# First convolution tap on ScalarE, two buffers for the first scan chunk, and weight casts issued during the attention heads

### Which function is being tuned?

```python
x = x + L0_attn(layernorm(x))     # normalised latent attention, 16 heads, linear in the keys
x = x + L0_ffn(layernorm(x))      # shared SwiGLU (1024 -> 2048 -> 1024) and 8 hash-routed experts
x = x + L1_attn(layernorm(x))     # two Mamba scans, forward and over the reversed sequence
x = x + L1_ffn(layernorm(x))      # int8 matmul: rows of x and columns of rhs scaled by absmax

def _mamba(h, Win, Wconv, bconv, Wx, Wdt, bdt, Alog, Dp, Wout):
    x, z = split(h @ Win, 2)
    xp = pad(x, 3 rows in front)
    x = silu(sum(xp[:, k:k + L, :] * Wconv[:, k] for k in range(4)) + bconv)
    dbc = x @ Wx
    dt = softplus(dbc[..., :32] @ Wdt + bdt)
    h_t = exp(dt_t * A) * h_(t-1) + dt_t * B_t * x_t          # 16 states per feature
    y = (sum_n h_t * C_t + Dp * x) * silu(z)
    return y @ Wout
```

### Which lines change?

- The 34 casts to `wmsc` are issued in the heads, five behind the transfers of each head pair from the second on, no longer behind the load of `W2E`.
- The first two `WIN` strips get a place of their own and are loaded when the experts end; strips 2 to 7 are no longer issued behind the wait for the stores of `XA`.
- In the norm, every second `HT` tile is made by DVE, ahead of the `XA` tiles.
- The int8 quantisation of `rhs` runs beside expert tiles 20 to 27, where it ran beside 24 to 31.
- Chunk 0 has a second `XZB` (over `SPL` and `SPR`) and a second `XC` (over `H0`, `H1`); ACT evicts tile dt + 1 before it applies SiLU to tile dt.
- In chunks 1 to 3 ACT makes the last tap's product straight from PSUM into `XC`; DVE adds the other three.
- Some semaphores are shared, and the row statistics go through one helper; the instructions are the same.

```diff
@@ heads_gpsimd
                 for oa, ia in fsc_jobs[hp * 4:(hp + 1) * 4]:
                     g.dma_start(out=oa, in_=ia).then_inc(fsc_done, 16)
+                if hp >= 1:
+                    for oa, ia in wsc_jobs[(hp - 1) * 5:hp * 5]:
+                        g.dma_start(out=oa, in_=ia).then_inc(wsc_done, 16)
@@ ffn_gpsimd
-            for oa, ia in wsc_jobs:
-                g.dma_start(out=oa, in_=ia).then_inc(wsc_done, 16)
@@ ffn_vector
-                if n >= 24:
-                    rhs_quantize(n - 24)
+                if 20 <= n < 28:
+                    rhs_quantize(n - 20)
@@ mnorm_sync
+            y.wait_ge(ey_mm, 32)
+            y.wait_ge(wsc_done, 16 * len(wsc_jobs))
+            for dt in range(2):
+                y.dma_start(out=WIN[dt][:], in_=dram(WSC[0], dt * 131072, [[1024, 128], [128, 8], [1, 128]])).then_inc(win_in[dt], 16)
@@ mnorm_scalar
-            for n in range(8):
+            for n in range(0, 8, 2):
                 h_tile(n)
             s.wait_ge(mlg_in, 32)
             for n in range(8):
-                h_tile(8 + n)
+                if n % 2 == 0:
+                    h_tile(8 + n)
                 h_evict(n)
@@ mnorm_vector
+            for n in range(1, 16, 2):
+                k = MORDER[n]
+                v.tensor_scalar(HT[n][:], xt(k), RS2[:, k:k + 1], NM2[:, k:k + 1], ALU.mult, ALU.add).then_inc(hv_ok, 1)
             for n, k in enumerate(MORDER):
@@ scan_sync
-            y.wait_ge(wsc_done, 16 * len(wsc_jobs))
             y.wait_ge(hln_ok, 16)
-            for i in range(3):
-                y.wait_ge(xa_out[i], 16 * (6 if i == 0 else 5))
...
-            for dt in range(KT):
+            for dt in range(2, KT):
                 load_win("x", 0, dt)
+            for i in range(3):
+                y.wait_ge(xa_out[i], 16 * (6 if i == 0 else 5))
@@ scan_scalar, x_evict
-                if i >= 1:
-                    s.wait_ge(cv_op, 4 * i)
+                xzb = XZBS[dt % 2] if c == 0 else XZB
+                if c == 0 and i >= 2:
+                    s.wait_ge(cv_op, cv_before(i - 1))
+                elif c >= 1:
+                    s.wait_ge(cv_op, cv_before(i))
...
+                if c >= 1:
+                    s.wait_ge(xs_ok, i)
+                    s.activation(XC[:], src[:, :], AF.Identity, scale=WCV[c // 2][:, dt * 4 + 3:dt * 4 + 4]).then_inc(xc_s, 1)
@@ scan_scalar
+            x_evict(0, 0)
             for dt in range(KT):
-                x_evict(0, dt)
+                if dt + 1 < KT:
+                    x_evict(0, dt + 1)
                 x_silu(0, dt)
@@ scan_vector, conv
-                v.tensor_scalar(XC[:], XZB[:, 3:3 + L], w[:, dt * 4 + 3:dt * 4 + 4], None, ALU.mult).then_inc(cv_op, 1)
+                if c == 0:
+                    v.tensor_scalar(xc[:], xzb[:, 3:3 + L], w[:, dt * 4 + 3:dt * 4 + 4], None, ALU.mult).then_inc(cv_op, 1)
+                else:
+                    v.wait_ge(xc_s, i - 7)
                 for k in range(3):
-                    v.wait_ge(cv_op, 4 * i + k + 1)
-                    v.scalar_tensor_tensor(XC[:], XZB[:, k:k + L], w[:, dt * 4 + k:dt * 4 + k + 1], XC[:],
+                    if c == 0 or k >= 1:
+                        v.wait_ge(cv_op, cv_before(i) + k + (1 if c == 0 else 0))
+                    v.scalar_tensor_tensor(xc[:], xzb[:, k:k + L], w[:, dt * 4 + k:dt * 4 + k + 1], xc[:],
                                            ALU.mult, ALU.add).then_inc(cv_op, 1)
```

More of the change, by code:

```diff
@@ L186, in build_program @@
         WXB = M.tile("WXB", KT * 64, BF16)
+        WIN = [M.tile(f"WIN{i}", KT * 128, BF16) for i in range(2)]
         par_end = M.top
@@ L208, in build_program @@
         HC = [M.tile(f"HC{i}", L, BF16) for i in range(3)]
+        h_at = M.top
         H = [M.tile(f"H{i}", L, BF16) for i in range(4)]
+        spl_at = M.top
         SPL = M.tile("SPL", L, F32)
@@ L214, in build_program @@
         ZT = M.tile("ZT", L, BF16)
-        WIN = [M.tile(f"WIN{i}", KT * 128, BF16) for i in range(2)]
         XL = [M.tile(f"XL{i}", L, F32) for i in range(2)]
@@ L223, in build_program @@
         CARRY = M.tile("CARRY", KT * N, BF16)
+        EX = Map(nc, spl_at, M.top)
+        XZBS = [XZB, EX.tile("XZB2", L + 4, F32)]
+        EX = Map(nc, h_at, M.top)
+        XCS = [XC, EX.tile("XC2", L, F32)]
         M.top = x_at
@@ L245, in blk, with row_stats @@
             return buf[:, kt * w + c0: kt * w + c0 + n]
+        bn_v = sem("bn_v")
+        bn_count = [0]
+        def row_stats(v, x, bn, mv, done):
+            v.bn_stats(bn[:, 0:6], x[:, 0:512]).then_inc(bn_v, 1)
+            v.bn_stats(bn[:, 6:12], x[:, 512:1024]).then_inc(bn_v, 1)
+            bn_count[0] += 2
+            v.wait_ge(bn_v, bn_count[0])
+            v.bn_aggr(mv, bn[:]).then_inc(done, 1)
         eye_in = sem("eye_in")
@@ L284, in build_program @@
         at_in = sem("at_in")
-        wphi_zero = sem("wphi_zero")
         bphi_ok = sem("bphi_ok")
-        lx_st = sem("lx_st")
         lx_mv = sem("lx_mv")
@@ L294, in build_program @@
         z_ad = sem("z_ad")
-        z_st = sem("z_st")
         z_mv = sem("z_mv")
@@ L316, in latent_gpsimd @@
                             allow_slow_non_contiguous=True).then_inc(at_in, 16)
-            g.wait_ge(wphi_zero, 1)
+            g.wait_ge(consts, 2)
             for h in range(2):
@@ L322, in latent_vector @@
         def latent_vector(v):
-            v.memset(WPHIF[:], 0.0).then_inc(wphi_zero, 1)
+            v.memset(WPHIF[:], 0.0).then_inc(consts, 1)
             def x_stats(k):
@@ L328, in x_stats @@
                     v.wait_ge(lx_mv, k - 3)
[L329 to L332, removed]
+                row_stats(v, xt(k), BNS[k % 2], MVA[:, 2 * k:2 * k + 2], lx_mv)
             def x_apply(k):
@@ L348, in z_add @@
                 v.wait_ge(z_ad, k + 1)
[L349 to L352, removed]
+                row_stats(v, ZN[k % 8], BNS[2 + k % 2], MVB[:, 2 * k:2 * k + 2], z_mv)
             def z_apply(k):
@@ L787, in build_program @@
         wo_ev = sem("wo_ev")
-        ly_st = sem("ly_st")
         ly_mv = sem("ly_mv")
@@ L856, in attnout_vector @@
                 v.wait_ge(wo_ev, k + 1)
[L857 to L860, removed]
+                row_stats(v, xt(k), BNS[k % 2], MVA[:, 2 * k:2 * k + 2], ly_mv)
                 if k >= 1:
@@ L882, in build_program @@
         rm_v = sem("rm_v")
-        rt_mm = sem("rt_mm")
         rs_v = sem("rs_v")
@@ L890, in build_program @@
         rs_out = sem("rs_out")
-        mx_st = sem("mx_st")
         mx_mv = sem("mx_mv")
@@ L1031, in ffn_tensor @@
                         mm = t.transpose(P2[3][:, jt * 128:(jt + 1) * 128], RMX[:, jt * 128:(jt + 1) * 128], EYEF[:])
-                    mm.then_inc(rt_mm, 1)
+                    mm.then_inc(rr_mm, 1)
                 t.wait_ge(w2_in[e % 2], 16 * (e // 2 + 1))
@@ L1071, in ffn_scalar @@
                 if e in (4, 5):
-                    s.wait_ge(rr_mm, e - 3)
+                    s.wait_ge(rr_mm, e - 2)
                     s.copy((RSREP0 if e == 4 else RIREP)[:], P2[3][:, :]).then_inc(rr_s, 1)
@@ L1116, in rhs_scale @@
             def rhs_scale():
-                v.wait_ge(rt_mm, 1)
+                v.wait_ge(rr_mm, 1)
                 v.reduce_max(MSC[:, 0:8], P2[3].rearrange("p (a b) -> p a b", a=8), axis=AX).then_inc(rs_v, 1)
@@ L1127, in rhs_quantize @@
                 v.wait_ge(rr_s, 2)
-                v.wait_ge(rr_mm, 2)
+                v.wait_ge(rr_mm, 3)
                 if kt >= 1:
@@ L1149, in ffn_vector @@
                     b = BNS[stat % 4]
[L1150 to L1153, removed]
+                    row_stats(v, xt(tile), b, MVB[:, 2 * tile:2 * tile + 2], mx_mv)
                     stat += 1
@@ L1158, in ffn_vector @@
                     rhs_scale()
-                if n >= 24:
-                    rhs_quantize(n - 24)
+                if 20 <= n < 28:
+                    rhs_quantize(n - 20)
         mlg_in = sem("mlg_in")
+        win_in = [sem(f"win_in{i}") for i in range(2)]
         mn_s = sem("mn_s")
@@ L1169, in build_program @@
         ht_ok = sem("ht_ok")
+        hv_ok = sem("hv_ok")
         ht_mm = sem("ht_mm")
@@ L1235, in mnorm_vector @@
             v.wait_ge(xt_v, len(UPD))
+            v.wait_ge(mn_v, 3)
+            v.wait_ge(rs_out, 16)
+            for i in range(2):
+                v.wait_ge(qr_out[i], 16 * 4)
+            for n in range(1, 16, 2):
+                k = MORDER[n]
+                v.tensor_scalar(HT[n][:], xt(k), RS2[:, k:k + 1], NM2[:, k:k + 1], ALU.mult, ALU.add).then_inc(hv_ok, 1)
             for n, k in enumerate(MORDER):
@@ L1244, in mnorm_tensor @@
                 half, kt = divmod(n, KT)
-                t.wait_ge(ht_ok, 8 * (half + 1))
+                t.wait_ge(ht_ok, 4 * (half + 1))
+                t.wait_ge(hv_ok, 4 * (half + 1))
                 if n < 4:
@@ L1266, in build_program @@
         zeros_ok = sem("zeros_ok")
-        win_in = [sem(f"win_in{i}") for i in range(2)]
```

(44 more changed lines are left out.)

### What did one profiled run look like?

One profiled execution on the slowest core, in us unless ns is written; L12 is line 12 of the kernel. 1 busy time (PEld: TensorE's weight loads), 2 busy tenths in 40 slices (PEclk: granted clock), 3 DMA queues, 4 the chain that ended last, 5 costly groups with the idle time before them and its releaser, 6 DMA issues.

```text
span 3253.8 us, 40908 instructions; the slowest of 8 cores (3226.8 to 3253.8 us)
## 1 busy us (share of the span) xinstructions
PE 2198.2 (68%) x12592; PEld 1101.9 (34%) x12592; DVE 2422.0 (74%) x2189; ACT 1686.2 (52%) x2478; POOL 1257.1 (39%) x682
## 2 busy tenths in 40 slices
PE   5777776978899996434665665566665565766656
PEld 2333333433344443212333333233333233333323
DVE  6877776623232425369999988999989999999958
ACT  2576765322122122534665795555965569756533
POOL 1111100101000001015665777566676667787810
PEclk9999998989899998666877788778787878877878
DMA  6442422599333995620000022000130001110062
GB/s 147 43 46 25 45 23 42 85 187 154 104 115 91 194 169 123 216 76 4 14 14 14 32 52 48 13 14 10 59 75 14 14 12 59 40 26 4 4 193 85
DMA packets 184723, 218.39 MB, mean 67 GB/s; under 512 B 112608, under 2 KB 114848, under 8 KB 182400
## 3 DMA queue, kind: packets, MB, share of 16 engines
q0 software_dynamic: 121904, 84.54, 19.6%
q1 hardware_dynamic: 62608, 131.24, 12.7%
HBM read 246.55 MB, written 55.57 MB: 93 GB/s over the span
## 4 chain that ended last, share of the span: by engine, by line
DVE 32%; PE 29%; issue 17%; ACT 9%; DMA 7%; POOL 4%; DVEq 1%; SPq 1%; ACTq 0%; POOLq 0%
DVE H L1800 12%; DVE XC L1767 4%; POOL HC L1379 4%; PE PS L1009 4%; PE PS L1024 3%; PE PS L994 3%; PE PS L1041 3%; DMA SW3H<-wfsc 3%; PE PS L997 3%; PE PS L1487 3%; DMA x_spill<-XL 3%; ACT DA L1690 2%; ACT DIAG L1666 2%; PE PS L536 2%; PE PS L1558 2%
## 5 line engine op out<-in xcount | busy, mean ns | idle before, releaser
L1379 POOL TENSOR_TENSOR HC<-H,CREP 128x1024 bf16<-128x1024 bf16 x512 | 1110.2, 2188 | 551.8 <-DVE H L1800 349.4
L1558 PE MATMUL PS<-DIAG,UT 128*128 128x128 bf16 x4096 | 389.0, 251 | 475.0 <-DVE H L1800 470.6
L1690 ACT ACTIVATE DA<-DT,ACOL 128x1024 bf16<-128x1024 bf16 x512 | 578.0, 1144 | 192.8 <-DVE H L1800 192.1
L1800 DVE TENSOR_TENSOR_SCAN H<-DA,CARRY,PS 128x1024 bf16<-128x1024 bf16 x256 | 581.6, 2326 | 41.9 <-POOL HC L1379 18.6
L1800 DVE TENSOR_TENSOR_SCAN H<-DA,ZEROB,PS 128x1024 bf16<-128x1024 bf16 x256 | 583.7, 2327 | 29.4 <-POOL HC L1379 9.5
L1558 PEld LDWEIGHTS PS<-DIAG,UT 128*128 128x128 bf16 x4096 | 317.4, 114 | 719.8 <-issue 700.1
L1568 PE MATMUL PS<-HC,EYEB 128*128 128x512 bf16 x1024 | 379.1, 459 | 110.5 <-DVE XS L1811 66.3
L1487 PE MATMUL PS<-HLN,WIN 128*128 128x512 bf16 x1024 | 306.6, 441 | 62.8 <-ACT SPR L1676 23.4
L1087 DVE SCALAR_TENSOR_TENSOR XTM<-PS,XTM 128x1024 f32<-128x1024 f32 x48 | 58.7, 1222 | 236.7 <-PE PS L1041 138.6
L536 PE MATMUL PS<-ZLN,WHD 128*128 128x512 bf16 x768 | 191.6, 397 | 3.9 <-ACT HH L636 2.7
L1060 ACT ACTIVATE H1B<-PS,FB 128x512 f32<-128x512 f32 x64 | 44.0, 688 | 289.8 <-PE PS L997 289.7
(11 more groups left out here) (232 smaller groups left out, 3634.9 us busy)
## 6 DMA issues: line engine op xcount, KB each, us to landing
W1E<-L_ffn_w POOLq DMA_DIRECT2D x8, 2048.0 KB, 25.4
SW1H<-wfsc SPq DMA_DIRECT2D x64, 256.0 KB, 5.4
SW3H<-wfsc SPq DMA_DIRECT2D x64, 256.0 KB, 5.5
W2E<-L_ffn_w POOLq DMA_DIRECT2D x8, 2048.0 KB, 30.3
WIN<-wmsc SPq DMA_DIRECT2D x64, 256.0 KB, 2.6
CREP<-bc_rows SPq DMA_DIRECT2D x16, 1024.0 KB, 4.7
XTM<-x_in SPq DMA_DIRECT2D x8, 1024.0 KB, 14.6
wfsc<-L_ffn_sw POOLq DMA_DIRECT2D x32, 256.0 KB, 10.8
```

What stands on the lines that cost most here:

```text
L1379: g.tensor_mul(HC[m % 3][:], H[m % 4][:], CREP[:, n * L:(n + 1) * L]).then_inc(hc_p, 1)
L1558: mm = t.matmul(P2[m % 2][:, b * 128:(b + 1) * 128], UT[u % 2][:, b * 128:(b + 1) * 128], DIAG[:, o:o + 128], start=True, stop=True)
L1690: s.activation(DA[m % 4][:], DT[u % 2][:], AF.Exp, scale=ACOL[c // 2][:, dt * N + n:dt * N + n + 1]).then_inc(da_ok, 1)
L1800: v.tensor_tensor_scan(H[m % 4][:], DA[m % 4][:], P2[m % 2][:, :], ZEROB[:, 0:1] if c % 2 == 0 else CARRY[:, k:k + 1], ALU.mult, ALU.add). ...
```

### What were the times without the change?

| what | before |
|---|---|
| time, median of 3 runs | 3263.71 us |
| profiled execution, its own time | 3255.38 us |
| span of its slowest core (core 4) | 3253.8 us |
| spans of the 8 cores | 3226.8 to 3253.8 us |
| DVE busy | 2422.0 us (74%) |
| PE busy | 2198.2 us (68%) |
| ACT busy | 1686.2 us (52%) |
| POOL busy | 1257.1 us (39%) |
| chain that ended last: DVE, PE, issue, ACT, DMA, POOL | 32%, 29%, 17%, 9%, 7%, 4% |

### Faster or slower?

Change in run time: -3.0%.

The changed kernel takes 3162.97 us (median); the kernel before took 3259.67 us beside it. The ratio is 0.9703, with a 95% interval from 0.967 to 0.9735: 97 us, or 3.0%, faster. The slowest core of the profiled execution has a span of 3164.0 us (before 3253.8), and the spans of the eight cores now lie between 3149.2 and 3164.0 us (before 3226.8 to 3253.8).

What follows compares the result with a forecast made beforehand. The prediction gave each place its own bound: transfers in SwiGLU's first two quarters, DVE in chunks 1 to 3. Gains of about 43, 20, 17 and 25 us sum to 105, giving 3158 us, between 3110 and 3200.

Steps and rivals of the forecast that it cites:

- four gains: SwiGLU, ahead of the scans, chunk 0 and chunks 1 to 3: about 43, 20, 17 and 25 us, together 105 us.
- The casts: SwiGLU's first two quarters, bound by transfers: moving the casts removes at most 62 us, counted at about 43 us.
- the heads had room for the casts: Heads: the DMA share of only 0.32 leaves room for the moved casts, so nothing was added there.
- The danger that the forecast named: Heads: weights late behind five casts, 30 us in each of seven pairs, 210 us, about 3370 us; slower given chance 0.03.
- Ahead of the scans: Norm: earlier quantising frees DVE and SP's queue, spills and stores start earlier, first WIN strips already there: about 20 us.
- Chunk 0's second buffers: Chunk 0: second buffers hide each tile's 2.41 us wait for ACT's copy over eight tiles: about 17 us.
- ACT's tap in the later chunks: Chunks 1 to 3, DVE-bound: first tap leaves DVE, part of its POOL wait moves on; 25 of at most 46 us.

### Why was the prediction right, and where its terms were off?

The forecast was 3158 us, between 3110 and 3200, from four gains that add up to 105 us. The kernel took 3162.97 us, 97 us less than before, and each gain is there. Undoing one part at a time raises the ratio to the kernel before from 0.9703 to 0.98 (casts), 0.9794 (the part ahead of the scans), 0.9755 (chunk 0's buffers) and 0.9741 (ACT's tap). In us of 3259.67 these are about 32, 30, 17 and 12, which sum to 91 of the 97. The small ones have intervals as wide as themselves and rest on the traces.

The main cause of the measured gain is that transfers and buffers stopped holding up the stages ahead of the scans. On core 4 these stages gave 44.5 (SwiGLU), 22.5 (experts and norm) and 26.7 us (chunk 0), and the scans, with half of the span, gave 11.2.

- The casts, forecast at 43 us: all of the second quarter's 32 us, a third of the first's 30. On core 4 the first quarter, up to its first product with SW2, went from 87.4 to 77.0 us and the second from 90.2 to 57.9, which is 42.8 us, as forecast. But core 4 was the core with the longest SwiGLU before (409.0 us, the others 384.5 to 402.3), and all eight now take 363.5 to 367.5. The kernel as a whole lost 30 us when the casts were put behind W2E again. The term was read from the slowest core's worst stage, and the time is set by whichever core is last over all its stages.
- That the heads had room for the casts was right: their DMA share went from 0.32 to 0.56, and the casts put back behind W2E shortened the heads by at most 2 us on core 4. The danger that the forecast named, head weights that come late and cost 210 us, did not come about.
- Ahead of the scans, forecast at 20 us with the strips: the mechanism was right and the size too small. Experts and norm gave 22.5 us and the strips about 9: with the whole part ahead of the scans undone chunk 0 took 50.7 us, against 41.8. SP's queue works in the order of its program: with the quantisation late, each spill stood behind the waits for the rows of rhs_q. With the quantisation alone put back the kernel took 3190.94 us. The shared HT tiles, also part of the change, made no difference with the quantisation late (25.9 us lost with them, 24.8 without); they were not taken out alone.
- Chunk 0's second buffers, forecast at 17 us: 18.7 us in the trace when they were taken away, and 2.41 us of waiting per tile back again.
- ACT's tap in the later chunks is the term that was mis-sized: it was counted at 25 us of at most 46. The scans got 4.1 to 11.2 us shorter on the eight cores, and 4.5 to 16.3 longer again with this tap alone put back. The forecast had the mechanism (part of the wait for POOL moves on) and took too small a part. All of it moved: on core 4 a later convolution, from its first tap's start to its last one's end, took 7.48 us before, 6.79 in the changed kernel and 7.46 with the tap put back on DVE, and 0.69 is about the tap's own 0.75. At the first convolution of chunk 2, one of the two longest, the tap put back took 6.08 us behind POOL and the other three 4.06; with the tap on ACT these three took 9.39. Over the span the first tap's busy time fell by 42.2 us, while the other taps' rose by 28.3 and DT's by 15.2, so that DVE was busy in the scans for 1562.55 us before and 1563.11 after. When DVE was made to wait for POOL before each later convolution, the taps fell from 1.966 to 1.284 us each, and 88.5 us of idle time with POOL as releaser stood in front of them: what the taps had paid is the wait for POOL's products, whichever tap comes first. DT, which adds two inputs in SBUF, was due while a product ran in 23 of its 32 times, before in 17, and ended 1.08 us behind that product. Why it meets POOL more often now is not shown, nor why DVE's idle time in the scans fell from 92.05 to 80.30 us, which is where core 4's 11.2 us come from.

The Trainium skill has this in "SBUF — State Buffer", section "Who interferes with whom": VectorE and GpSimd share one pair of SBUF ports, and a VectorE instruction with two SBUF inputs contends with a GpSimd instruction that reads SBUF. The trace agrees: taps with XZB and XC as inputs take 4.06 us for three while POOL rests and up to 9.39 while it works. The three taps left on DVE are such instructions. The tap that moved has one such input, so that sentence does not speak of it, but it was held up too, for 6.08 us at the longest.

The forecast sum held partly because errors cancelled: about 13 us too much for the casts and 14 for the tap, 11 too little ahead of the scans.

### What carries over to other kernels?

A queue that issues transfers in program order is a shared resource like an engine: look at what its waits hold back, and move early the work whose result the queue waits for. Before an operation is taken off an engine that waits for another one, see whether the wait belongs to the operation or to the moment; if the next operation needs the same thing, only the operation's own time is won. And a stage's loss read from the slowest core can be larger than what the kernel gets back (43 us read here, 30 got): compare that stage over all cores.

### What was not expected of the hardware?

DVE's wait for POOL is nearly always for one product (POOL makes one, HC, for each scan), not for all that stand in POOL's queue. In the changed kernel 46 of core 4's 96 taps with two inputs took longer than their own 1.28 us. Of these, 44 ended 1.08 us behind the product that POOL had under way when they were due. In 12 of the 44 POOL's next product had begun without a gap; it took 3.1 us, where one takes 2.1 otherwise, so the tap went first and the product waited. Rows of the changed kernel's timeline in narrow windows, in which the taps stand singly (the product under way when the first of them was due ran from 1513.93 to 1516.07 us):

```profile
1514.73 2.42 DVE L1802 SCALAR_TENSOR_TENSOR XC<-XZB,WCV,XC 128x1024 f32<-128x1024 f32 x1
1516.02 3.10 POOL L1400 TENSOR_TENSOR HC<-H,CREP 128x1024 bf16<-128x1024 bf16 x1
1517.26 2.95 DVE L1802 SCALAR_TENSOR_TENSOR XC<-XZB,WCV,XC 128x1024 f32<-128x1024 f32 x1
```

Two taps are the exception, at the same places on all eight cores: the first of the first convolution in chunk 2 and in chunk 3. The one in chunk 2 was due at 1920.23 us, in the middle of a product of POOL (seven in 14.57 us, 2.08 each), and it ran only when the seventh had ended at 1925.75: two products that began after the tap was due still went first, 5.5 us in all. With the tap put back on DVE, the first tap, with one SBUF input and 0.75 us alone, waited there in the same way and took 6.08 us. The Trainium skill says in "SBUF — State Buffer", section "SBUF: two separate sides", that whichever of the two starts first gets the shared pair of ports for the whole instruction. The 44 agree; why two taps waited through three products is not known.
